# Shared statistics and two input buffers in the first routing, and attention's first batch by halves

**Trace summary.** How to read it: one execution, slowest core, us unless ns; L and a number is a source line. 1 busy time by engine, 2 the same in 40 slices (tenths; PEclk the granted TensorE clock), 3 DMA queues, 4 the chain that set the end, 5 groups by cost and what they waited for, 6 DMA issues and landing times. The chain is left out here.

```text
span 1637.3 us, 29003 instructions
## 1 busy us (share of the span) xinstructions
PE 1442.5 (88%) x9500; PEld 1295.6 (79%) x9501; DVE 1092.3 (67%) x2834; ACT 689.7 (42%) x1348; POOL 805.8 (49%) x793
## 2 busy tenths in 40 slices
PE   4897699999999982899999999998089999999995
PEld 4675499999999871788888888887079989999995
DVE  4998566667667744768777777764166665777762
ACT  3431244344344431355554554553044444454442
POOL 1533643334344306234557557553525655777664
PEclk9999999999999995999999999998589999999998
DMA  4441375657566536234434434421257676777753
GB/s 136 158 141 38 101 229 160 213 150 240 164 212 202 190 131 190 81 121 121 136 129 161 138 129 160 136 91 70 90 158 154 130 152 113 165 143 161 162 96 46
DMA packets 186171, 233.25 MB, mean 142 GB/s; under 512 B 15329, under 2 KB 164321, under 8 KB 186081
## 3 DMA queue, kind: packets, MB, share of 16 engines
q1 hardware_dynamic: 143072, 154.44, 29.8%
q0 software_dynamic: 43008, 77.63, 21.4%
HBM read 121.00 MB, written 111.02 MB: 142 GB/s over the span
## 5 line engine op out<-in xcount | busy, mean ns | idle before, releaser
L920 POOL DMA_INDIRECT out<-m_yo,m_xg x160 | 269.9, 1687 | 181.6 <-ACT m_yo L1116 109.4
L1054 PE MATMUL psum<-m_w2h,m_hh 128*128 128x256 f32 x1092 | 310.7, 284 | 0.0
L1054 PE MATMUL psum<-m_w2h,m_hl 128*128 128x256 f32 x1092 | 309.0, 283 | 0.0
L1054 PE MATMUL psum<-m_w2l,m_hh 128*128 128x256 f32 x1092 | 308.9, 283 | 0.0
L910 POOL DMA_INDIRECT m_xg<-rows,m_gidx x160 | 164.6, 1029 | 223.8 <-ACT m_yo L1111 182.6
L1103 ACT ACTIVATE m_h<-psum 128x512 f32<-128x512 f32 x320 | 189.8, 602 | 186.3 <-PE psum L1026 185.9
L1136 DVE TENSOR_TENSOR m_xl<-psum,m_xh 128x512 fp32r<-128x512 f32 x160 | 104.9, 687 | 202.4 <-ACT m_xh L1092 201.7
L1150 DVE TENSOR_TENSOR m_hl<-m_h,m_hh 128x512 fp32r<-128x512 f32 x320 | 222.4, 695 | 11.0
L1054 PEld LDWEIGHTS psum<-m_w2l,m_hh 128*128 128x128 f32 x1092 | 209.3, 192 | 1.7
L1054 PEld LDWEIGHTS psum<-m_w2h,m_hh 128*128 128x128 f32 x1092 | 209.2, 192 | 1.7
L1054 PEld LDWEIGHTS psum<-m_w2h,m_hl 128*128 128x128 f32 x1092 | 209.3, 192 | 0.0
(11 more groups left out here) (216 smaller groups left out, 3030.0 us busy)
## 6 DMA issues: line engine op xcount, KB each, us to landing
rows<-m_empty SPq DMA_DIRECT2D x16, 1440.0 KB, 6.1
m_xg<-rows SPq DMA_DIRECT2D x80, 288.0 KB, 3.3
y<-m_yo SPq DMA_DIRECT2D x80, 256.0 KB, 2.3
raw<-w SPq DMA_DIRECT2D x32, 512.0 KB, 5.4
m_raw<-w SPq DMA_DIRECT2D x32, 512.0 KB, 5.4
r_xc<-x SPq DMA_DIRECT2D x16, 512.0 KB, 4.4
rows<-r_xn SPq DMA_DIRECT2D x8, 1024.0 KB, 7.1
at_xa<-x SPq DMA_DIRECT2D x16, 512.0 KB, 4.9
```

Source lines behind the costliest of these rows:

```text
L920: pool.indirect_dma_start(stream[:, :], bass.IndirectOffsetOnAxis(xg[j % NXG][:, t, TOKEN:TOKEN + 1].bitcast(U32), axis=0), yo[b][:, t, :] ...
L1054: last = pe.matmul(out, a[p][:, f, at + t * P:at + (t + 1) * P], b[w][:, f, :], start=(n == 0), stop=(n == 3 * FC - 1))
```

**Starting point.**

| | before |
|---|---|
| time, median of 3 | 1637.99 us (1637.61 to 1639.74) |
| profiled execution's own time | 1639.06 us |
| its span | 1637.3 us |
| PE busy | 1442.5 us, 88% |
| DVE busy | 1092.3 us, 67% |
| ACT busy | 689.7 us, 42% |
| POOL busy | 805.8 us, 49% |

**Task.**

```python
def ffn(x, gate_w, w1, w2):            # x: 8192 x 256
    probs = sigmoid(x @ gate_w.T)      # 16 experts
    top_vals, sel = top_k(probs, 2)
    weights = top_vals / (top_vals.sum(-1, keepdims=True) + 1e-06)
    # rank of every pick among its expert's picks, in token order; past
    # capacity 1280 a pick is dropped; slot = expert * 1280 + rank
    h = gelu(einsum('ecd,edf->ecf', padded, w1))
    y = einsum('ecf,efd->ecd', h, w2)  # gathered back by slot
    return (gathered * weights).sum(picks)

x = x + 0.5 * ffn(layernorm(x), gate_w, w1, w2)
x = x + attention(layernorm(x), W_qkv, b_qkv)   # 8 batches of 1024, causal
x = x + 0.5 * ffn(layernorm(x), gate_w, w1, w2)
```

**Change tried.** In the first routing ScalarE takes the statistics of the first four tiles of each chunk (means by an accumulated sum, then, with a GpSimd step between, the squares of the differences), VectorE those of the other four. There are two input buffers. The choice is made on -(1 + exp) instead of on its reciprocal, so that only the two picked values are inverted, and tile and row of a slot come from the slot itself. The loop over chunks is written out. Attention's inputs and weights are loaded during the last pair of experts, the clears of the row buffer come earlier in a pair, the weights are split before the first batch's sums, and that batch's statistics, norm, turns and first projections go by halves of four tiles.

```diff
+    def preload_attention(self, sp):
+        for h in range(2):
+            sp.dma_start(self.xa[:, h * HALF:(h + 1) * HALF, :], ...).then_inc(self.xa_in[h], 16)
+        sp.dma_start(self.raw_w[:], ...).then_inc(self.at_w_in, 16)
...
@@ Router
-        self.xc = sb("xc", [P, TPC, D], F32)
+            self.xc = [sb(f"xc{q}", [P, TPC, D], F32) for q in range(2)]
 def load(self, sp, c, h):
-        after(sp, self.normed, (c - 1) * TPC + (h + 1) * HALF)
+        after(sp, self.normed, (c - 2) * TPC + (h + 1) * HALF)
+    def act_means(self, act, c):
+        act.wait_ge(self.x_in[c % 2][0], c // 2 * 16 + 16)
+        for j in range(HALF):
+            last = act.activation(self.unused[:, j, :], self.xc[c % 2][:, j, :], ACT.Identity, scale=1.0 / D,
+                                  accum_out=self.mv[:, j, 0:1])
+        last.then_inc(self.means, 1)
+    def pool_mean16(self, pool, c):
+        pool.wait_ge(self.means, c + 1)
+        stand_alone(pool, self.s)
+        pool.tensor_scalar(self.mean16[:], self.mv[:, 0:HALF, 0], 1.0 / 16.0, None, ALU.mult).then_inc(self.mean16_ok, 1)
+    def act_squares(self, act, c):
+        act.wait_ge(self.mean16_ok, c + 1)
+        for j in range(HALF):
+            last = act.activation(self.unused[:, j, :], self.xc[c % 2][:, j, :], ACT.Square, bias=self.mean16[:, j:j + 1],
+                                  scale=-1.0 / 16.0, accum_out=self.mv[:, j, 1:2])
+        last.then_inc(self.squares, 1)
 def dve_stats(self, dve, c):
+        after(dve, self.meanvar, c)
+        dve.wait_ge(self.x_in[c % 2][1], c // 2 * 16 + 16)
+        for j in range(HALF, TPC):
+            last = dve.bn_stats(self.stats[:, j, :], self.xc[c % 2][:, j, :])
@@ dve_largest, dve_choose
-        link(dve.tensor_scalar(self.ex1[:], self.ex[:], 1.0, None, ALU.add))
-        link(dve.reciprocal(self.prob[:], self.ex1[:]))
+        link(dve.tensor_scalar(self.ex1[:], self.ex[:], -1.0, -1.0, ALU.mult, ALU.add))
...
-        dve.tensor_tensor(self.sum1[:], self.top[:, :, 0], self.top[:, :, 1], ALU.add)
+        dve.reciprocal(self.prob[:], self.top[:, :, 0:TOPK].rearrange("p j k -> p k j"))
@@ dve_place, first routing
-        link(dve.tensor_copy(self.rank_i[:], self.rank[:]))
-        dve.tensor_scalar(self.high[:], self.rank_i[:], 7, None, ALU.arith_shift_right)
-        dve.scalar_tensor_tensor(self.tile1[:], self.idf[:], float(TPE), self.over[:], ALU.mult, ALU.add)
-        link(dve.tensor_scalar(self.low[:], self.rank_i[:], P - 1, None, ALU.bitwise_and))
-        dve.tensor_copy(self.lowf[:], self.low[:])
-        link(dve.tensor_tensor(self.tilef[:], self.high[:], self.tile1[:], ALU.add))
...
+        link(dve.tensor_scalar(slot, self.at_slot[:], float(NSLOT), None, ALU.min))
+        dve.tensor_scalar(self.high[:], slot, 7, None, ALU.logical_shift_right)
+        link(dve.tensor_scalar(self.low[:], slot, P - 1, None, ALU.bitwise_and))
+        dve.tensor_copy(self.tilef[:], self.high[:])
+        link(dve.tensor_copy(self.lowf[:], self.low[:]))
@@ route_phase: all engines now run "for c in range(CHUNKS): step(c)"
                 def step(c):                       # POOL
                     if there(c, 2):
+                        r.pool_mean16(pool, c + 2)
                         r.pool_scale(pool, c + 2)
                     r.pool_onehots(pool, c)
                 def step(c):                       # ACT
+                    if there(c, 2):
+                        r.act_means(act, c + 2)
                     if there(c, 1):
-                        r.act_turn(act, c + 1)
+                        r.act_turn(act, c + 1, [0, 1])
+                        if there(c, 2):
+                            r.act_squares(act, c + 2)
+                        r.act_turn(act, c + 1, [2, 3])
                         r.act_exp(act, c + 1)
                     if there(c, 2):
                         r.act_norm(act, c + 2)
+                r.act_means(act, 0)
+                r.act_squares(act, 0)
                 r.act_norm_turn(act, 0)
+                r.act_means(act, 1)
                 r.act_exp(act, 0)
+                r.act_squares(act, 1)
                 r.act_norm(act, 1)
@@ expert_phase, SyncE
-                        if j % GPE == 2 and first:
-                            clear(i * 2 + j // GPE)
+                        if j in (1, 3) and first:
+                            clear(i * 2 + j // 2)
+                        if first and i is end and j == GPE:
+                            s.preload_attention(sp)
@@ attention_phase
-                scale(0)                           # POOL, behind 16 gathers
+                scale_half(0)
+                scale_half(1)
-                turn_x(0)                          # PE
+                turn_x(0, [0, 1])
                 pe.wait_ge(w_ok, 3)
-                qk(0)
+                qk(0, [0, 1])
+                turn_x(0, [2, 3])
+                qk(0, range(2, PROJ_QK))
...
-                for u in range(TPC // 2):          # DVE, ahead of the weights' split
-                    combine(0, u)
-                    norm_stats(0, (2 * u, 2 * u + 1))
-                norm_mean_var(0)
...
+                for h in range(2):                 # DVE, behind the weights' split
+                    for u in range(h * HALF // 2, (h + 1) * HALF // 2):
+                        combine(0, u)
+                        norm_stats(0, (2 * u, 2 * u + 1))
+                    norm_mean_var(0, h)
+                low_x(0, [0, 1])
+                low_qk(0, [0, 1])
+                low_x(0, [2, 3])
+                low_qk(0, range(2, PROJ_QK))
```

More of the change, by code:

```diff
@@ L92, in preload @@
         sp.dma_start(self.raw2_0[:], self.w2[0:FF, :].rearrange("(c p) d -> p c d", p=P)).then_inc(self.preloaded, 16)
+    def preload_attention(self, sp):
+        for h in range(2):
+            sp.dma_start(self.xa[:, h * HALF:(h + 1) * HALF, :], self.x[h * HALF * P:(h + 1) * HALF * P, :].rearrange(
+                "(j p) d -> p j d", p=P)).then_inc(self.xa_in[h], 16)
+        sp.dma_start(self.raw_w[:], self.wqkvT.rearrange("(c p) e -> p c e", p=P)).then_inc(self.at_w_in, 16)
+        with self.nc.allow_non_contiguous_dma("a bias per partition, once"):
+            sp.dma_start(self.bqk[:], self.bqkv[0:2 * D].rearrange("(m p) -> p m", p=P)).then_inc(self.at_w_in, 16)
+        sp.dma_start(self.bv[:], self.bqkv[2 * D:3 * D].partition_broadcast(P)).then_inc(self.at_w_in, 16)
 def setup_constants(nc, ctx, s, gate_wT):
@@ L125, in setup_constants @@
     s.preloaded = ctx.enter_context(nc.semaphore("preloaded"))
+    s.xa = sb("xa", [P, TPC, D], F32)
+    s.raw_w = sb("raw_w", [P, DC, 3 * D], F32)
+    s.bqk = sb("bqk", [P, 2 * DC], F32)
+    s.bv = sb("bv", [P, D], F32)
+    s.nc = nc
+    s.xa_in = [ctx.enter_context(nc.semaphore(f"xa_in{h}")) for h in range(2)]
+    s.at_w_in = ctx.enter_context(nc.semaphore("at_w_in"))
     s.psum = ctx.enter_context(nc.psum_tensor("psum", [P, 8 * BANK], F32))
@@ L181, with norm_factors @@
 NORM_STEPS = 4
[L184 to L186 removed]
+def norm_factors(pool, s, mv, vareps, rstd, shift, sem, n, tiles=slice(0, TPC)):
     stand_alone(pool, s)
[L188 removed]
+    pool.tensor_scalar(vareps[:, tiles], mv[:, tiles, 1], EPS, None, ALU.add).then_inc(sem, 1)
     pool.wait_ge(sem, n + 1)
[L190 removed]
+    pool.tensor_tensor(rstd[:, tiles], vareps[:, tiles], s.minus_half[:, tiles], ALU.pow).then_inc(sem, 1)
     pool.wait_ge(sem, n + 2)
[L192 removed]
+    pool.tensor_tensor(vareps[:, tiles], mv[:, tiles, 0], rstd[:, tiles], ALU.mult).then_inc(sem, 1)
     pool.wait_ge(sem, n + 3)
     stand_alone(pool, s)
[L195 removed]
+    pool.tensor_scalar(shift[:, tiles], vareps[:, tiles], -1.0, None, ALU.mult).then_inc(sem, 1)
 class Router:
@@ L217, in __init__ @@
         self.CHAIN = 13 if picks else 11
-        self.xc = sb("xc", [P, TPC, D], F32)
+        if picks:
+            self.xc = [sb(f"xc{q}", [P, TPC, D], F32) for q in range(2)]
+            self.mean16 = sb("mean16", [P, HALF], F32)
+            self.unused = sb("unused", [P, HALF, D], F32)
+        else:
+            self.xc = [sb("xc", [P, TPC, D], F32)] * 2
         if picks:
@@ L258, in __init__ @@
             self.to_slot = sb("to_slot", [P, PICKS], U32)
-        self.x_in = [sem(f"x_in{h}") for h in range(2)]
+        if picks:
+            self.x_in = [[sem(f"x_in{q}{h}") for h in range(2)] for q in range(2)]
         self.stat = sem("stat")
@@ L266, in __init__ @@
             self.xn_out = sem("xn_out")
+            self.means = sem("means")
+            self.mean16_ok = sem("mean16_ok")
+            self.squares = sem("squares")
         self.turned = sem("turned")
@@ L316, in load @@
     def load(self, sp, c, h):
-        after(sp, self.normed, (c - 1) * TPC + (h + 1) * HALF)
-        sp.dma_start(self.xc[:, h * HALF:(h + 1) * HALF, :], self.half(self.source, c, h)).then_inc(self.x_in[h], 16)
+        after(sp, self.normed, (c - 2) * TPC + (h + 1) * HALF)
+        sp.dma_start(self.xc[c % 2][:, h * HALF:(h + 1) * HALF, :],
```

(101 more changed lines are left out.)

32 lines of the change are left out of this document (14 added, 18 removed).

**Predicted.** The prediction took TensorE to limit most of the span, with the change acting where TensorE waits, in the first routing and attention's first batch. Its sum was 1638.0 - 7 - 0.5, about 1630.5 us, range 1625 to 1634.5.

**After the run.** Change in run time: -0.61%.

The changed kernel took 1628.91 us (median of 4, 1627.0 to 1629.98), beside 1638.78 us for the kernel before on the same chip: ratio 0.9939, 95% interval 0.9922 to 0.9956. That is 9.9 us less, faster, and inside the range of the prediction.

What follows compares the result with a forecast made beforehand.

Steps and rivals of the forecast that it cites:

- 7 us to attention: Attention's first batch: projection starts at about 641.3 instead of 649.5 us, less about 1.5 us; gain 7 us.
- about nothing to the routing: First routing: chunk gains, startup cost and last chunks together give about 0, between -6 and +3 us.
- passed on whole: After attention's head: the 7 us gain reaches the end undiminished, as TensorE is busy afterwards.
- the last two intervals: End of the first routing: the last chunks give back about 1.5 us.
- the five between: First routing's middle: five chunks gain 0.5 us each, 2.5 us together.
- a loop over ScalarE: Routing chunk: exponent, norm, means (2.5 us), turn, then 9.3 us to the next exponent close at about 16.9 us.
- VectorE's own work: Routing chunk: without the long reciprocal and half the statistics, VectorE's chain alone goes from 17.4 to about 14.7 us.
- startup cost of 4 us: First routing's start: means, squares and their GpSimd step stand in the path of chunks 0 and 1, about 4 us later.
- TensorE's turns of the second half: Attention's first batch: these turns come after the first half's projection units, costing about 1.5 us of the lead.
- the row of gathers: Attention's start: GpSimd issues 16 gathers at 1.25 us each, the last at 633.6 us, and these don't get shorter.
- earlier loads and clears: Attention's opening: earlier input loads and clears start the phase about 1 us sooner.
- The side named as the way to slower: Squares reload ScalarE's function table twice a chunk, 1.28 us each, some 20 us, giving about 1651 us; slower had chance 0.03.

**Why the prediction was right in its sum and wrong in its parts.**

**Main cause.** The forecast was 7.5 us less, to 1630.5 us; measured were 9.9 us, to 1628.91 us. The forecast gave 7 us to attention and about nothing to the routing (between 6 us less and 3 us more); another 0.5 us of its sum has no term behind it. It was the other way: the first routing ended 8.5 us sooner (the expert phase opened at 160.29 instead of 168.74), and attention's head gave 5.2 us. With the routing's part alone the kernel took 1633.77 us against 1639.83 us, so the routing is the larger part and not nothing. Inside the routing two pieces gave it, the shorter selection with the loop written out (5.8 us) and the second input buffer (5.15 us); the sharing of the statistics took 2.5 us back.

**Right in part by luck.** The routing's gain of 8.5 us lies outside the range that the forecast gave it. That the total still fell inside the range is because two other terms erred the other way: attention gave 1.8 us less than forecast, and of the lead, which was to be "passed on whole", 2.6 us were lost before the last matmul. With those two as forecast the kernel would have come to about 1622.5 us, below the range.

**The failed step: the period of a routing chunk.** Laid against the forecast's terms for the routing, by the uses of the ranks: the start came 2.4 us later (forecast 4), the last two intervals gave 1.2 us (forecast 1.5), and the five between gave 9.7 us, where the forecast had 2.5 us. The forecast closed a loop over ScalarE (exponent, norm, means, turn, then 9.3 us up to the next exponent) at 16.9 us, a gain of 0.5 us on 17.4 us; its terms as named add up to 16.7 us. Measured was a mean of 15.4 us. Where that loop closes without a wait, between the exponents at 77.69 and 91.68, it takes 14.0 us. From the exponent to the first copy are 5.7 us instead of 6.8 us, mostly because the four means take 1.6 us (0.40 us each with the accumulator's read), not 2.5 us. From that copy to the next exponent are 8.3 us instead of 9.9 us, because the last sixteen gate matmuls took 2.0 us instead of 3.5 us, as TensorE's clock rose for a moment. It did so in every other chunk: intervals between exponents alternate between 14.0 and 16.8 us, and in the longer one ScalarE waited. At the slow pitch throughout this loop would close at about 15.5 us, by an estimate from these rows.

**What sets the period.** Three ways close a chunk, and the longest counts. The first is VectorE's own work: 17.4 us before, 14.8 us after, where the forecast had 14.7 us. The second begins when VectorE takes the ranks and builds the one-hots (7.7 us to the end of the last one), goes on through TensorE's last list matmul (0.5 us) and the turns and logits of the chunk after next, with ScalarE's copies between, and ends with the rank matmuls, 6.9 us: 15.1 us. The third is the forecast's, over ScalarE's norm and means. In the trace the intervals between the uses of the ranks alternate, 15.1 and 15.6 us, a mean of 15.4 us. In the shorter ones ScalarE waits about 1.0 us for the turns, so the second way sets them. In the longer ones ScalarE comes straight from its means, and TensorE waits 0.41 and 0.45 us for its copy: there the third way adds its 0.4 us. The timelines of ACT and PE show one of each, without and with ScalarE's wait:

```profile
83.39 1.06 ACT L423 ACTIVATE r_xnT<-psum 128x512 f32<-128x512 f32 x2
98.54 0.60 ACT L423 ACTIVATE r_xnT<-psum 128x512 f32<-128x512 f32 x1 [1.06 <-PE psum L415]
```

```profile
84.12 1.94 PE L444 MATMUL psum<-gw,r_xnT 128*128 128x64 f32 x8 [0.41 <-ACT r_xnT L423]
```

That VectorE's sum is not what binds was shown by runs. With three quarters of VectorE's remaining statistics left out, 1.0 us per chunk, the ranks were used at the same times to 0.15 us and the waits for them grew from 0.86 to 1.85 us and from 0.36 to 1.34 us. With all statistics back on VectorE, its own work rose to 16.36 us, which became the period, without a wait. How the other two ways share the period is read from the trace alone: no run moved the means behind the first copies.

**What each piece is worth.** By the start of the expert phase: 168.74 before; 162.98 with the new selection and the loop written out, one buffer and all statistics on VectorE; 157.83 with the second buffer as well; 160.29 once half the statistics go to ScalarE. So the shorter selection, with the loop written out, gave 5.8 us (the two were not run apart), the second buffer 5.15 us (with one buffer VectorE waited 9.1 and 2.4 us for chunk 1 and 5.0 and 1.5 us for chunk 2), and the sharing took 2.5 us back. Each chunk in the middle takes about 1.0 us less with it, 5.0 us in all, but at the start its steps stand in the only chain there is, and the first ranks were used at 42.77 instead of 35.32. Of these 7.5 us, 0.9 us came with chunk 0 (its norm started at 14.69 instead of 13.83), 5.0 us with the squares of chunk 1 and ScalarE's wait of 2.93 us for its norm's factors (norm at 31.48 instead of 25.63), and 1.6 us with the means of chunk 2, ahead of chunk 1's copies. The kernel without sharing took 1623.92 us, ratio to before 0.9904 (0.9887 to 0.9920) against 0.9939 (0.9922 to 0.9956) with it. So the change as made is not the best form of itself. The forecast's startup cost of 4 us for the sharing was the right mechanism, too small by 3.5 us, and hidden beside it was the buffer's gain of 5 us, which the forecast left out of the sum. Measured from the kernel before, chunk 0's ranks come only 2.4 us later.

The pieces don't add. Under the sharing the old selection costs 2.0 us at the end of the routing and nothing that the total shows (1627.54 us), since there the ways over TensorE and ScalarE were already nearly as long: the period went from 15.4 to 15.63 us only.

**Attention.** The halving, with the loads and the weights' split moved ahead, took the first projection from 35.0 to 28.4 us after the first gather. From there to the first copy of a value tile it took 1.3 us longer, so 5.2 us arrive. TensorE's turns of the second half, now between the projections, are 0.8 us of that (639.50 to 640.30); some 0.4 us more are two further projection matmuls at the slow pitch of 0.43 us instead of 0.23 us before the clock rose. The forecast had 1.5 us for this, and 7 us for the whole. What is missing lies in two places, 1.4 and 1.0 us, of which 0.6 us came back in other steps. One is the row of gathers, 1.4 us: the forecast said that they don't get shorter, and they got longer, 20.5 us from first to last instead of 19.1 us, because VectorE's weight split runs beside the first two (1.59 and 2.50 us from start to start instead of 1.25 us). With the split moved between the halves, these two ran at 1.25 us and two in the middle became slow instead, 1.87 and 2.50 us. The Trainium skill describes such a thing in "SBUF — State Buffer", section "🔬 SBUF: two separate sides": a transfer issued from GpSimd needs that engine to write its descriptors, and while VectorE runs an instruction in a mode that takes both port pairs, GpSimd is locked out of the pair that they share. The same section of the Trainium skill names instructions with two inputs in SBUF as well, but only against a GpSimd instruction that reads SBUF. The trace agrees in kind: gathers of 0.95 us became 1.29 and 1.57 us beside a conversion of 0.96 us; that the conversion runs in that mode is not shown. The longest, 2.19 us, stood beside the subtraction of 1.76 us, which has two inputs in SBUF; whether it is the shared ports that hold it there, no run shows. The other place is 1 us, which earlier loads and clears were to give at the phase's opening. Against the kernel before it did not come: from the expert phase's first split to the first gather are 445.76 us before and 445.83 us after. Without these moves, with the routing's part alone, the stretch took 447.24 us, but over all kernels run it scatters from 444.15 to 447.24 us, so a term of 1 us can't be read from it.

**The side named as the way to slower**, that the squares make ScalarE reload its function table twice a chunk, did not happen: it loaded a function table once in the whole routing (1.28 us at 3.12 us), squares included.

**Left open.** From the first copy of a value tile to the last matmul the lead shrinks from 13.6 to 11.0 us, in code that the change leaves alone in the main. It shrinks with the routing's part alone as well (8.4 to 6.7 us), though there the first projection was only 7.6 us sooner, and 0.8 us came between it and the copy, as the clock rose earlier in the projections. Executions of one kernel differ by 2 to 3 us, and no step was found that holds the loss.

**What to carry to other kernels.**

Before pricing a cut on the busiest engine, write down every loop through the engines that closes in one iteration, with each engine's fixed order, and look for the wait that the cut will open: here 2.6 us less work on VectorE gave 2.0 us, and the next microsecond nothing. Price startup and steady state apart. Moving work to an idle engine gained about 1.0 us per chunk in the middle, 5.0 us in all, and cost 7.5 us before the first one, so with eight chunks it lost. When a change has several parts, run it without each: here one part made it slower. And the shadow of a row of GpSimd gathers is no free place for VectorE's copies and subtractions: here it made the row 1.4 us longer.

**What the runs showed of the hardware.**

**The granted clock can read 1.00 where TensorE runs at half of it.** The record of the kernel before gives 1.00 for all of the routing, but its sixteen last gate matmuls take 3.51 us there. Below are the changed kernel's windows (length of the window, PE busy with matmuls begun, PEclk, DMA share, GB/s), and then its timeline of PE at the last gate matmuls of three chunks:

```profile
52.00:56.00 4.00, 3.39 (x17) 1.00 0.96 267
56.00:60.00 4.00, 4.00 (x32) 1.00 0.75 258
60.00:64.00 4.00, 2.44 (x16) 0.79 0.01 4
64.00:68.00 4.00, 3.33 (x16) 0.50 0.49 163
...
84.00:88.00 4.00, 3.88 (x19) 0.50 0.99 280
88.00:92.00 4.00, 3.64 (x32) 0.80 0.42 147
92.00:96.00 4.00, 2.51 (x12) 0.63 0.01 2
```

```profile
68.50 1.94 PE L444 MATMUL psum<-gw,r_xnT 128*128 128x64 f32 x8
...
104.92 3.51 PE L444 MATMUL psum<-gw,r_xnT 128*128 128x64 f32 x16
...
120.43 1.96 PE L444 MATMUL psum<-gw,r_xnT 128*128 128x64 f32 x16
```

Where the record says 0.50, at 68.50 and 104.92, a gate matmul takes 0.22 to 0.24 us, just as long as in the kernel before under its 1.00. At 120.43 sixteen take 1.96 us; the window 120 to 124 reads 0.93. So here the 1.00 ahead of the record's first fall does not give the level: the pitch of like matmuls does. Read so, the kernel before ran its routing at 1.2 GHz throughout, and the changed one rose to 2.4 GHz for about 3 us in every other chunk (near 60, 90 and 120 us); ahead of two of these TensorE had been busy for 7.39 us of the 8 us from 52 to 60 and for 7.52 us of those from 84 to 92. The lower mean clock on record (0.928 after, 0.963 before) is therefore no sign of a slower TensorE. No run held the clock up, so what it is worth was not measured.

**Accumulated sums on ScalarE cost less than a norm of the same tile**: 0.40 us with the read, against 0.50 us for a norm with scale and bias per partition (4.03 us for eight). The square of the differences, with a bias per partition and the read, took 0.49 us.
